# Two cross-attention layers on one core: the bias products of the second layer's combined weight, folded into 257-column matmuls

**Trace summary.** How to read it: one execution, slowest core, us unless ns; L and a number is a source line. 1 busy time by engine, 2 the same in 40 slices (tenths; PEclk the granted TensorE clock), 3 DMA queues, 4 the chain that set the end, 5 groups by cost and what they waited for, 6 DMA issues and landing times.

```text
span 674.3 us, 12482 instructions
## 1 busy us (share of the span) xinstructions
PE 667.2 (99%) x4091; PEld 591.2 (88%) x4091; DVE 518.6 (77%) x1225; ACT 427.4 (63%) x1042; POOL 486.9 (72%) x393
## 2 busy tenths in 40 slices
PE   9999999999999999999999999999999999999998
PEld 8877988988898898889889888988988898898877
DVE  4888786877878687787868778786877878687765
ACT  4766657566665756666575666657566665756652
POOL 0296958778595877859587785958778596876662
PEclk9999999999999999999999999999999999999999
DMA  9902004040310405031050503104050310402003
GB/s 302 307 1 79 33 8 165 1 172 0 120 51 7 164 0 171 0 121 50 4 167 0 171 0 124 47 6 165 0 171 0 124 48 8 164 0 79 1 1 125
DMA packets 35729, 53.21 MB, mean 79 GB/s; under 512 B 5632, under 2 KB 14080, under 8 KB 35712
## 3 DMA queue, kind: packets, MB, share of 16 engines
q1 hardware_dynamic: 35712, 53.00, 23.5%
HBM read 36.18 MB, written 16.81 MB: 79 GB/s over the span
## 4 chain that ended last, share of the span: by engine, by line
PE 92%; SPq 3%; DVE 3%; DMA 1%; issue 1%; ACT 0%; POOL 0%; DVEq 0%
PE bank L432 78%; PE bank L439 12%; PE bank L447 1%; DMA wv_sb<-in_L_xattn_Wv_dram 1%; SPq L342 1%; SPq L343 1%; DVE wv_sb L1052 1%; SPq L337 0%; PE bank L565 0%; PE bank L548 0%; DVE stats L1234 0%; DVE x_even L1229 0%; SPq L339 0%; DVE wc_lo L1028 0%; SPq L330 0%
## 5 line engine op out<-in xcount | busy, mean ns | idle before, releaser
L1434 POOL TENSOR_TENSOR prod<-n,u_b 128x512 f32<-128x512 f32 x64 | 81.3, 1293 | 42.1 <-DVE n L1245 39.1
L1026 DVE SCALAR_TENSOR_TENSOR y_lo<-bank,terms,y_hi 128x512 fp32r<-128x512 f32 x64 | 47.8, 748 | 62.6 <-ACT y_hi L799 62.6
L1466 POOL TENSOR_TENSOR r<-n,gamma_b 128x512 f32<-128x512 f32 x60 | 75.7, 1295 | 0.2 <-DMA out_dram<-r 0.2
L1473 POOL TENSOR_TENSOR r<-r,beta_b 128x512 f32<-128x512 f32 x60 | 75.8, 1295 | 0.0
L799 ACT ACTIVATE y_hi<-bank,terms 128x512 fp32r<-128x512 f32 x64 | 43.9, 686 | 39.7 <-PE bank L432 39.7
L1427 POOL TENSOR_TENSOR rstd<-var_eps,minus_half 128x2 f32<-128x2 f32 x32 | 22.4, 699 | 64.6 <-DVE var_eps L1241 64.5
L801 ACT ACTIVATE pc_hi<-bank 128x512 fp32r<-128x512 f32 x32 | 19.1, 598 | 66.9 <-PE bank L432 66.9
L891 ACT ACTIVATE bank<-e,neg 128x256 f32<-128x256 f32 x64 | 30.0, 469 | 36.0 <-DVE neg L1171 36.0
L1209 DVE SCALAR_TENSOR_TENSOR r<-bank,rinv,r 128x512 f32<-128x512 f32 x60 | 44.7, 746 | 8.9 <-PE bank L432 8.9
L432 PE MATMUL bank<-wv_hi,wc_hi 128*128 128x512 f32 x128 | 51.5, 402 | 0.0
L432 PE MATMUL bank<-xT_hi,wqk_hi 128*128 128x512 f32 x128 | 51.2, 400 | 0.0
(11 more groups left out here) (218 smaller groups left out, 2367.3 us busy)
## 6 DMA issues: line engine op xcount, KB each, us to landing
out_dram<-r SPq DMA_DIRECT2D x15, 1024.0 KB, 5.5
x_even<-in_x_dram SPq DMA_DIRECT2D x8, 1024.0 KB, 7.1
ctxn<-in_ctx_dram SPq DMA_DIRECT2D x16, 512.0 KB, 3.8
x_odd<-in_x_dram SPq DMA_DIRECT2D x8, 1024.0 KB, 7.4
rb<-r_rows SPq DMA_DIRECT2D x15, 256.0 KB, 3.9
wq_sb<-in_L_xattn_Wq_dram SPq DMA_DIRECT2D x4, 256.0 KB, 4.3
wv_sb<-in_L_xattn_Wv_dram SPq DMA_DIRECT2D x2, 512.0 KB, 8.5
wq_sb<-in_L_xattn_Wq_dram SPq DMA_DIRECT2D x1, 1024.0 KB, 11.7
```

The lines of the kernel that those rows point to most:

```text
L1026: i = dve.scalar_tensor_tensor(dst, src, bias, high.bitcast(F32), ALU.add, ALU.subtract)
L1434: pool.tensor_tensor(prod[j % 2][:], N[:, j, :], u_b[1][:], ALU.mult).then_inc(prod_ready, 1)
L1466: pool.tensor_tensor(r[:, j, :], N[:, j, :], gamma_b[:], ALU.mult).then_inc(scaled_ready, 1)
L1473: pool.tensor_tensor(r[:, j, :], r[:, j, :], beta_b[:], ALU.add).then_inc(resid_ready, 1)
```

**Timings so far.**

| what | value |
|---|---|
| median of 3 runs (lowest to highest) | 676.31 us (674.97 to 676.85) |
| the profiled execution's own time | 676.5 us |
| its span in the trace | 674.3 us |
| PE busy | 667.2 us (99%) |
| DVE busy | 518.6 us (77%) |
| POOL busy | 486.9 us (72%) |
| ACT busy | 427.4 us (63%) |
| PE busy in 24 to 28 us | 3.44 of 4.00 us |
| PE busy in 46 to 51 us, 51 to 56 us | 4.08 and 4.10 of 5.00 us |
| PE idle from 59 us to the end, by waits | 0.6 us |
| granted TensorE clock, every stretch read | 1.00 |
| DMA share in 20 to 30 us | 1.00 |
| DVE's two instructions that normalise the second half's rows, at 59.88 us | 1.00 us |
| ACT ends the last product for beta (`betaq`) | 49.16 us |

**Task.**

```python
def layer0(emb, latent, Wq, bq, Wk, bk, Wv, bv, gamma, beta):      # 32 pairs of sequences
    q, k, v = emb @ Wq + bq, latent @ Wk + bk, latent @ Wv + bv
    w = softmax(q @ k.T / sqrt(512), axis=1)                        # over the queries
    x = w @ v + emb
    return (x - mean(x)) * rsqrt(var(x) + 1e-6) * gamma + beta

def layer1(query, key, Wq, bq, Wk, bk, Wv, bv, Wo, bo):
    Q, K, V = query @ Wq + bq, key @ Wk + bk, key @ Wv + bv
    return query + (softmax(Q @ K.T * 512**-0.5) @ V) @ Wo + bo

x = layer0(x, ctx_512, ...)      # x (32, 256, 512), ctx_512 (32, 256, 256)
x = layer1(x, ctx_512, ...)
```

**Patch.**

- `bk1` is loaded, one element per partition, into a 257th column of `wkT1`. The broadcast load `bk1_b` (256 KB) and `bk1_col` are gone.
- `weight_product` for the second layer makes each block of Wqk1 with 257 columns in a bank of its own (four banks used instead of two); column 256 is Wq1 bk1. VectorE scales it into `terms[1]` (one small instruction per block), in place of four dot products of 512 columns (`row_terms1`).
- `column_products1`, one-column matmuls with `wkT1` as weights placed between those of the second half of Wvo, is replaced by four matmuls after that half: the weights are `betaq` spread over 128 columns, 257 columns move, and every partition gets the same row. VectorE picks the column terms from that row with two products with the identity (`column_terms1`).
- In iteration 0 GpSimd takes its work in another order: rstd of the first half, the first of the two sums for bv Wo, rstd of the second half, the row products, and then the last sum, which `bo1` waits for. Before it was rstd (after the first sum), last sum, row products, rstd.
- VectorE cuts the second half of Wvo ahead of the column terms; before, it did so behind them.

```diff
--- before.py
+++ after.py
@@ -49,10 +49,10 @@
 PREP1A = tiles("wqT1", 4) + tiles("wkT1", 2) + tiles("wvT1", 2)
-PREP1B = tiles("wqk1", 2)
-PREP1C = [("wvo", 0), ("u1", 0), ("c1", 0), ("wvo", 1), ("bo1", 0)]
-
-PREP_BANKS = (7, 3, 4, 0, 1, 2, 5, 6) + (0, 1, 2, 3, 4, 5) + (2, 3, 6, 7) + (3, 1, 0, 6, 7)
+PREP1B = tiles("wqk1", 4)
+PREP1C = [("wvo", 0), ("u1", 0), ("wvo", 1), ("c1", 0), ("bo1", 0)]
+
+PREP_BANKS = (7, 3, 4, 0, 1, 2, 5, 6) + (0, 1, 2, 3, 4, 5) + (2, 3) + (6, 7, 2, 3) + (3, 1, 6, 0, 7)
 
@@ -221,17 +221,16 @@
             wk1_sb = sb("wk1_sb", [P, KC, D], scope=stage1)
-            wkT1 = sb("wkT1", [P, KD, C], scope=stage1)
+            wkT1 = sb("wkT1_bk1", [P, KD, C + 16], scope=stage1)
             wv1_sb = sb("wv1_sb", [P, KC, D], scope=stage1)
...
             bk0_b = sb("bk0_b", [P, D], scope=stage1)
-            bk1_b = sb("bk1_b", [P, D], scope=stage1)
             betaq = sb("betaq", [P, KD], scope=stage1)
-            bq1_col, bk1_col = sb("bq1_col", [P, KD], scope=stage1), sb("bk1_col", [P, KD], scope=stage1)
-            dots = [sb(f"dots{n}", [P, KD + KC + 1], scope=stage1) for n in range(2)]
+            bq1_col = sb("bq1_col", [P, KD], scope=stage1)
+            dots = [sb("dots0", [P, KD + KC + 1], scope=stage1)]
         NT = pair("nT", [P, KD, J * P])
@@ -336,15 +335,14 @@
             sp.dma_start(wq1_sb[:], wq1.rearrange("(k p) e -> p k e", p=P)).then_inc(loaded["wq1"], 16)
-            sp.dma_start(bk1_b[:], bk1.partition_broadcast(P)).then_inc(loaded["rows1"], 16)
             with nc.allow_non_contiguous_dma("two vectors, one element per partition"):
...
             with nc.allow_non_contiguous_dma("two vectors, one element per partition"):
-                for t, v in ((bq1_col, bq1), (bk1_col, bk1)):
-                    sp.dma_start(t[:], by_partition(v)).then_inc(bq1_loaded, 16)
+                sp.dma_start(wkT1[:, :, C], by_partition(bk1)).then_inc(loaded["bk1"], 16)
+                sp.dma_start(bq1_col[:], by_partition(bq1)).then_inc(bq1_loaded, 16)
 
@@ -439,15 +437,11 @@
 
-            def weight_product(it, L, wqT, wkT, k):
-
-                g, h = divmod(k, 2)
-                dst = begin(it, f"wqk{L}", g) if h == 0 else at((f"wqk{L}", g))
-                for e in range(KD):
-                    mm = pe.matmul(dst[:, h * C:(h + 1) * C], wqT[:, e, k * P:(k + 1) * P], wkT[:, e, :],
-                                   start=e == 0, stop=e == KD - 1)
-                if h == 1:
-                    end(mm, f"wqk{L}", g)
+            def weight_product(it, k):
+
+                dst = begin(it, "wqk1", k)
+                end(product(dst[:, 0:C + 1], [(wqT1[:, e, k * P:(k + 1) * P], wkT1[:, e, 0:C + 1]) for e in range(KD)]),
+                    "wqk1", k)
 
@@ -534,22 +528,9 @@
                     wait_emptied(pe, it, "wkT1", g)
+                pe.wait_ge(loaded["bk1"], 16)
                 for k in range(KD):
-                    weight_product(it, 1, wqT1, wkT1, k)
-
-            def column_products1(it):
-
-                pe.wait_ge(bq1_complete, 1)
-                dst = begin(it, "c1")
-                weights = [wkT1[:, e, c * P:(c + 1) * P] for c in range(KC) for e in range(KD)]
-                weights += [bk1_col[:, e:e + 1].to_broadcast([P, P]) for e in range(KD)]
-                for n, w in enumerate(weights):
-                    c, e = divmod(n, KD)
-                    mm = pe.matmul(dst[:, c:c + 1], w, betaq[:, e:e + 1], start=e == 0, stop=e == KD - 1)
-                    if n < len(weights) - 1:
-                        yield
-                end(mm, "c1")
-                yield
+                    weight_product(it, k)
 
@@ -557,17 +538,14 @@
                 end(product(dst[:], [(wvT1[:, h, 0:P], wo1_sb[:, h, :]) for h in range(KD)]), "wvo", 0)
-                pe.wait_ge(u_ready, 2)
+                pe.wait_ge(u_ready, 1 + KD)
                 spread(it, "u1", terms[1])
                 dst = begin(it, "wvo", 1)
-                small = None
-                for h in range(KD):
-                    mm = pe.matmul(dst[:], wvT1[:, h, P:2 * P], wo1_sb[:, h, :], start=h == 0, stop=h == KD - 1)
-                    if h == KD - 1:
-                        end(mm, "wvo", 1)
-                    small = small or column_products1(it)
-                    for _ in range(KC + 1):
-                        next(small)
+                end(product(dst[:], [(wvT1[:, h, P:2 * P], wo1_sb[:, h, :]) for h in range(KD)]), "wvo", 1)
+                pe.wait_ge(bq1_complete, 1)
+                dst = begin(it, "c1")
+                end(product(dst[:, 0:C + 1], [(betaq[:, e:e + 1].to_broadcast([P, P]), wkT1[:, e, 0:C + 1])
+                                              for e in range(KD)]), "c1")
                 pe.wait_ge(bvwo_ready, KD + 2)
@@ -810,7 +788,7 @@
 
-                g, h = divmod(k, 2)
+                g, h = divmod(k, 2) if L == 0 else (k, 0)
                 wait_filled(act, it, f"wqk{L}", g)
@@ -835,7 +813,9 @@
                 for g in range(2):
-                    copy_bank(it, "wkT1", g, two(wkT1, g))
+                    wait_filled(act, it, "wkT1", g)
+                    act.activation(wkT1[:, 2 * g:2 * g + 2, 0:C], at(("wkT1", g))[:].rearrange("p (k c) -> p k c", c=C),
+                                   ACT.Copy).then_inc(emptied[BANK["wkT1", g]], 1)
                 for g in range(2):
@@ -1107,29 +1087,28 @@
 
-            def row_terms1(it, blocks):
-                dve.wait_ge(loaded["wq1"], 16)
-                dve.wait_ge(loaded["rows1"], 16)
-                for k in blocks:
-                    dot(dots[1][:, k:k + 1], wq1_sb[:, k, :], bk1_b[:], (wk0_sb, wv0_sb)[k // 2], k % 2)
-                if blocks[-1] < KD - 1:
-                    return
-                dots_done()
-                dve.wait_ge(gscale_ready, 1)
-                dve.tensor_tensor(terms[1][:, :KD], dots[1][:, :KD], gscale[:], ALU.mult).then_inc(u_ready, 1)
-
             def prepare1b(it, g):
-                low_wqk(it, 1, lambda k: gscale[:, k:k + 1], (g,))
+
+                for k in (2 * g, 2 * g + 1):
+                    bank, scale = at(("wqk1", k)), gscale[:, k:k + 1]
+                    dve.wait_ge(prep_hi, counted["prep"] + 1)
+                    dve.tensor_scalar(terms[1][:, k:k + 1], bank[:, C:C + 1], scale, None, ALU.mult).then_inc(u_ready, 1)
+                    low_weights(it, "wqk1", k, [[h[:, k, :] for h in WQK[1]]], [bank[:, 0:C]], [scale])
 
...
                 dve.wait_ge(betaq_ready, KD)
-                dve.wait_ge(bq1_loaded, 16 * 2)
+                dve.wait_ge(bq1_loaded, 16)
                 dve.tensor_tensor(betaq[:], bq1_col[:], betaq[:], ALU.add).then_inc(bq1_complete, 1)
...
                 wait_filled(dve, it, "c1")
-                dve.tensor_scalar(ccol[1], at(("c1", 0))[:, 0:KC + 1], SCALE, None, ALU.mult)\
+                bank = at(("c1", 0))
+                for c in range(KC):
+                    q = slice(c * P, (c + 1) * P)
+                    dve.tensor_tensor_reduce(E0[:, 0, 0, q], bank[:, q], ident[:], SCALE, 0.0,
+                                             ALU.mult, ALU.add, ccol[1][:, c:c + 1])
+                dve.tensor_scalar(ccol[1][:, KC:KC + 1], bank[:, C:C + 1], SCALE, None, ALU.mult)\
                    .then_inc(emptied[BANK["c1", 0]], 1)
@@ -1254,8 +1233,6 @@
                     statistics(0)
-                    if not it.back:
-                        row_terms1(it, (3,))
                     add(1)
@@ -1316,8 +1293,8 @@
                 if not it.back:
+                    low_wvo(it, 1)
                     column_terms1(it)
-                    low_wvo(it, 1)
                 if it.back and not it.before_last:
@@ -1362,7 +1339,6 @@
                 if begin_it:
-                    row_terms1(it, (0,))
                     prepare1b(it, 0)
@@ -1381,8 +1357,6 @@
                         low(it, "wc", b, halves(WC[1], b), halves(WC[0], b), per=2)
-                if begin_it:
-                    row_terms1(it, (1, 2))
                 if it.back:
@@ -1495,15 +1469,17 @@
                 if it.front:
+                    rstd_of(it, 0)
                     if begin_it:
                         bv_wo_sum(2)
-                    rstd_of(it, 0)
-                    if begin_it:
-                        bv_wo_sum(1)
+                        rstd_of(it, 1)
                         wait_emptied(pool, it, "u1")
...
                         row_products(it, (0, 1), 0)
-                    rstd_of(it, 1)
+                    if begin_it:
+                        bv_wo_sum(1)
+                    else:
+                        rstd_of(it, 1)
 
```

More of the change, by code:

```diff
@@ L258, in two_cross_attentions @@
         loaded = {n: sem(f"{n}_loaded") for n in
-                  ("wv0", "rows0", "rows1", "cols", "wq1", "wk1", "wv1", "wo1")}
+                  ("wv0", "rows0", "bk1", "cols", "wq1", "wk1", "wv1", "wo1")}
         ident_ready, consts_ready, zeroed = sem("ident_ready"), sem("consts_ready"), sem("zeroed")
```

**Outcome.**

| | before | changed |
|---|---|---|
| median | 676.35 us (674.75 to 676.85, 6 runs) | 681.10 us (679.75 to 682.52, 6 runs) |
| span of the profiled execution | 674.3 us | 679.3 us |

The account below looks back on a forecast made before the run. TensorE bounds the kernel through when it leaves iteration 0: `bo1` ends at 63.1 against 59.8 us, 3.3 us later, less 0.5 at the front, giving 679.0 us, between 676.3 and 682.0; slower 0.61.

Parts of the forecast that it names:

- What bounds the time: Whole kernel: TensorE, busy 99% of the span, sets the end, so what counts is when it leaves iteration 0.
- TensorE's own work shrinks: Iteration 0: second half of Wvo costs about 3.59 us, four half-width matmuls add 1.8 us, `c1` ends near 56.0 us.
- `bo1` waits for GpSimd's last sum: End of iteration 0: the sum stands behind second rstd and row products; `bo1` starts at 62.0, ends at 63.1 us.
- The second variance: VectorE, normalisation in iteration 0: ends near 57.5 us, against 58.50 us before.
- the 4.5 counted: GpSimd, from second variance to `bo1`: rstd 0.7, row products 2.50 and last sum 1.27 us.
- VectorE and GpSimd hinder each other: Iteration 0: the 2.80 us long sum falls on the normalisation of the first rows; 1.6 us given back.
- Half a microsecond at the front: TensorE between 24 and 28 us: dropping the broadcast load gives back 0.5 of 0.56 us idle.
- what follows the wait: TensorE after some 6 us idle: `bo1` runs from 62.0 to 63.1 us; no slower clock counted.
- The way to the other side: Iteration 0: no hindering, order costs 2 us less, kernel near 675.8 us; chances: faster 0.12, within 0.3% 0.27.

**Why the prediction had the direction and the wait right, and missed part of the size.**

The main cause is GpSimd's order in iteration 0. The last of the two sums for bv Wo came to stand behind the second rstd and the row products, so TensorE stood still for 5.67 us ahead of `bo1`, and its clock fell meanwhile. Put alone into the kernel before, the new order took it from 676.6 to 683.9 us, 7.3 us; taken out of the changed kernel, the time went from 681.1 to 673.8 us, again 7.3 us. Everything else in the change (257 columns, the row on all partitions, no dots on VectorE, one broadcast load less) is worth 2.8 us in the other direction, with the old order (676.6 to 673.8) as with the new (683.9 to 681.1). The sum, 4.5 us, agrees with the measured loss of 4.75 us.

Point by point, the prediction being 679.0 us between 676.3 and 682.0, and slower as the likeliest outcome; measured 681.1:

- **What bounds the time.** It said that TensorE sets the end and that what counts is when it leaves iteration 0. Right: the projection of the next pair begins 4.94 us later, and the span is 5.0 us longer.
- **TensorE's own work shrinks.** It said that the second half of Wvo takes 3.59 us and `c1` 1.8, with TensorE done near 56.0 us. Measured 3.60, 1.90 and 55.6 us. Right.
- **`bo1` waits for GpSimd's last sum.** It put the start at 62.0 us with some 6 us of idle time; measured 61.30 and 5.67 us:

```profile
61.30 2.08 PE L430 MATMUL bank<-wq_sb,ones_r 128*128 128x512 f32 x2 [5.67 <-POOL wq_sb L1395]
```

The wait is right; that its size came so close is partly luck. The second variance ended at 56.4 us and not at 57.5, 1.1 us early, and the chain from there to `bo1` took 4.9 us against the 4.5 counted, since the row products took 2.67 and the last sum 1.44 us.

- **VectorE and GpSimd hinder each other.** It added 1.6 us for the long sum beside the normalisation. The normalisation of two blocks took 3.03 us, against 1.94 before, so 1.1 us more: right in kind, too big in size. The longest of the four normalising instructions took 2.57 us and the shortest 0.53; the long one was issued 0.07 us behind GpSimd's sum and ended at 53.7 us, 0.3 us after that sum. Once the long sum was moved, in the kernel before, VectorE's product of 128x4 elements for `terms` took 0.16 us instead of 2.18: the old place of the sum had a cost of this kind too. The Trainium skill, in SBUF — State Buffer, "Who interferes with whom", says that of a VectorE instruction in a two-port mode and a GpSimd instruction the one issued first takes the shared port pair for the whole instruction, and that the other blocks fully. The trace agrees, with the 2.57 us behind a sum of 2.36 us.
- **Half a microsecond at the front.** It counted 0.5 us for the broadcast load that goes. TensorE reached the weight product at 30.46 instead of 30.55 us: 0.1 us. The waits for the transposes of Wk1 and Wv1 (0.4 and 0.2 us) went, but one of 0.8 us for the load of Wq1, which stands ahead of the removed load, came in their place. One execution says little here: in the profiled executions of the three kernels that keep all of the change but GpSimd's order or the idle wait, TensorE reached the weight product at 29.98, 30.46 and 30.50 us, and with the old loads and the new order at 31.03 us. So the half microsecond is neither shown nor refuted.
- **The step that failed: what follows the wait.** The prediction took `bo1` and the transposes behind it at the lengths of before. While TensorE idled, the granted clock fell from 1.00 to 0.50, and it stayed at that 1.2 GHz level until about 66 us; `bo1` took 2.08 us instead of 1.10, and the 24 transposes 3.94 instead of 2.62, together 2.3 us that the sum lacked. That is nearly the whole miss: up to the start of `bo1` the sum came to 2.8 us of loss, and 2.6 us were measured. With the wait filled by matmuls on ones, `bo1` took 1.12 us and the kernel 679.3 us, 1.8 us less than the changed kernel. The Trainium skill, in TensorE: Matmul & The Clock Gate, "HAM oscillation — how this bites in real kernels", describes waits long enough that TensorE's next burst starts at 1.2 GHz; the trace agrees, with 0.50 from 59.5 us, after idling since 55.6.

The way to the other side, a neutral or faster kernel near 675.8 us should the order cost 2 us less, didn't come: the order costs 7.3 us. But the part that TensorE gained was real: with GpSimd's old order TensorE takes 3.1 us less from the start of Wvo to `bo1`, gives back 0.86 us in a wait for the bank of `c1`, and the kernel takes 673.8 us.

**What to carry to other kernels.**

When a change shortens one engine's work and reorders another's, time the two apart: here one is worth -2.8 us and the other +7.3. The time in which an engine waits for a value is the place for side work: GpSimd idled 2.88 us ahead of the first rstd, and the long sum, 2.36 us, fitted in there; behind the rstd it ran beside VectorE's normalisation and made that 1.1 us longer. And a wait on TensorE can have a second price, the matmuls behind it at the low clock: here 2.3 us on top of 2.6, after 5.67 us of idle time.

**What the runs showed of the hardware that was not expected.**

In the changed kernel with GpSimd's last sum alone moved, to right behind the long one, TensorE idled for only 2 us (from 56.4 to 58.5 us) and worked again before the clock fell in the profiled execution: 1.00 in the first half microsecond of the transposes, 0.53 in the next, then 0.50. The columns are the stretch and its length, the busy time (and instructions) of PE, PEld, DVE, ACT and POOL, the granted clock, the DMA share and GB/s.

```profile
58.50:59.00 0.50, 0.49 (x4) 0.49 (x5) 0.50 (x1) 0.00 (x0) 0.50 (x1) 1.00 0.19 74
59.00:59.50 0.50, 0.50 (x5) 0.50 (x4) 0.50 (x1) 0.07 (x1) 0.50 (x2) 0.53 0.00 0
59.50:60.00 0.50, 0.50 (x4) 0.50 (x3) 0.50 (x2) 0.50 (x2) 0.50 (x1) 0.50 0.00 0
```

So the clock fell while TensorE was at work, half a microsecond after a wait. Only three of that kernel's ten runs had a mean granted clock under 1.00, all at 0.997, against 0.995 in all six of the changed kernel with its 5.7 us wait; and they took no longer than the other seven (median 676.83 against 676.87 us). A reason that fits, but that no run shows: by the 2.6 us that they take at the full clock the transposes would be through at about 61.1 us, an estimate, and ScalarE began to round them only at 61.47 us, so the projection would have had to wait in any case.
